# An audio tower's attention block: four of eight top-k masks and a weight conversion from VectorE to GpSimd, two products from GpSimd to VectorE, and a new instruction order on four engines

### Which function is being tuned?

```python
# x: (64, 250, 256)
h = einsum("bmi,oi->bmo", concat([mean_of_4_frames(x), fourier(pos)]), W) + b
n = layernorm(h)                                  # eps 1e-5, no weights
q, k, v = split(n @ w_qkv + b_qkv)                # 16 heads of 16
scores = einsum("bhnd,bhmd->bhnm", q, k) * 16 ** -0.5
mask = top_k(scores, int(0.1 * 63))               # 6 keys per query
attn = softmax(where(mask, scores, -1e9))
h = h + einsum("bhnm,bhmd->bhnd", attn, v) @ w_out + b_out
s = max(act_scale, 1e-5)
xi = clip(round(layernorm(h) / s), -127, 127)
h = h + (xi * s) @ (ternary_weight - 1).T + bias  # int32 weights of 0, 1, 2
```

### What was edited?

The masks of halves `01`, `0`, `1` and `2` go from one VectorE instruction each to eight GpSimd instructions each, one for each head. They no longer read the scores in PSUM: they compare the shifted scores `z` in SBUF with `gap`, the sixth largest minus the largest, which a small VectorE instruction makes. The exponential therefore writes a tile of its own, `ex`, instead of overwriting its input. The product of mask and exponential of both halves of tile 3 goes from GpSimd to VectorE. The ternary weight is converted by GpSimd, and the five small instructions on the quantisation scale stand behind the first `hn` on VectorE. A bank whose mask is GpSimd's is let go by `z` alone. The lists of all four engines are in a new order, with new banks of PSUM.

```diff
--- before.py
+++ after.py
@@ -45,32 +45,32 @@
 
 ORDERS = {
     "pool": """
-        frames:1 frames:11 frames:21 frames:31 hb:1 hb:0 hb:2 keep:0 keep:01 hb:3 keep:11 keep:1 keep:21 keep:2
-        keep:31 keep:3 h2b:0 h2b:1 h2b:2 h2b:3
+        frames:1 frames:11 frames:21 frames:31 hb:0 ffn:0 hb:1 mask:01 hb:2 keep:01 mask:0 keep:0 mask:1 hb:3
+        keep:11 keep:1 mask:2 keep:21 keep:2 h2b:0 h2b:1 h2b:2 h2b:3
     """,
     "act": """
-        pos:0 spread:0 spread:1 spread:3 spread:2 bk:0 lvar1:0 rstd1:0 hx:0 hnT:0 k:0 lvar1:1 q:0 rstd1:1 k:01
-        q:01 hx:1 v:0 hnT:1 lvar1:2 rstd1:2 q:1 hx:2 k:1 q:11 k:11 v:1 lvar1:3 hnT:2 rstd1:3 exp:0 exp:01 hx:3
-        k:2 q:2 hnT:3 k:21 q:21 exp:11 v:2 k:3 exp:1 q:3 k:31 q:31 pT:01 pT:11 exp:21 v:3 pT:0 exp:2 pT:1 ln:0
-        pT:21 rden:0 ln:1 exp:31 pT:2 rden:1 exp:3 ln:2 rden:2 lvar2:0 pT:31 rq:0 pT:3 lvar2:1 ln:3 rq:1 rden:3
+        pos:0 spread:1 spread:3 spread:2 spread:0 bk:0 lvar1:0 rstd1:0 hx:0 hnT:0 k:01 lvar1:1 q:01 rstd1:1 q:0
+        k:0 hx:1 v:0 hnT:1 lvar1:2 rstd1:2 q:11 k:11 hx:2 k:1 q:1 hnT:2 exp:01 v:1 lvar1:3 exp:0 rstd1:3 q:2 k:2
+        q:21 k:21 pT:01 hx:3 v:2 hnT:3 exp:11 exp:1 pT:0 k:3 q:3 q:31 k:31 ln:0 exp:21 rden:0 exp:2 pT:1 pT:11
+        v:3 pT:21 pT:2 exp:3 exp:31 ln:1 ln:2 rden:1 rden:2 pT:3 pT:31 lvar2:0 rq:0 ln:3 rden:3 lvar2:1 rq:1
         lvar2:2 rq:2 lvar2:3 rq:3
     """,
     "dve": """
-        frames:0 frames:01 st1:0 mv1:0 hn:0 frames:2 st1:1 mv1:1 frames:3 hn:1 st1:2 crow:0 mv1:2 ffn:0 max:01
-        hn:2 max:0 st1:3 mask:0 z:0 mv1:3 mask:01 z:01 hn:3 max:11 max:1 z:11 mask:1 z:1 mask:11 max:21 max:2
-        z:21 mask:21 mask:2 z:2 max:31 max:3 z:31 oT:0 mask:31 z:3 mask:3 h2:0 oT:1 st2:0 mv2:0 oT:2 h2:1 qf:0
-        st2:1 xi:0 mv2:1 h2:2 st2:2 xiT:0 qf:1 oT:3 mv2:2 y:0 xi:1 qf:2 h2:3 xiT:1 st2:3 xi:2 mv2:3 y:1 xiT:2
-        qf:3 xi:3 y:2 xiT:3 y:3
+        frames:0 frames:01 st1:0 mv1:0 hn:0 scl:0 st1:1 frames:2 mv1:1 hn:1 frames:3 st1:2 crow:0 mv1:2 max:01
+        hn:2 gap:01 z:01 max:0 st1:3 z:0 mv1:3 gap:0 max:1 max:11 hn:3 z:1 gap:1 mask:11 z:11 max:2 max:21 gap:2
+        z:2 z:21 mask:21 oT:0 max:3 max:31 mask:3 z:3 z:31 mask:31 keep:3 keep:31 oT:1 oT:2 h2:0 st2:0 mv2:0
+        h2:1 st2:1 qf:0 mv2:1 xi:0 oT:3 h2:2 qf:1 xiT:0 st2:2 h2:3 mv2:2 st2:3 xi:1 mv2:3 y:0 qf:2 xiT:1 qf:3
+        xi:2 xi:3 y:1 xiT:2 xiT:3 y:2 y:3
     """,
     "pe": """
-        warm:3@7 warm:2@6 warm:0@5 warm:1@4 pos:0@3 fill:4@0 tok:0@5 fill:4@0 tok:01@5 fill:1@0 crow:0@3<pos:0 fill:1@0 tok:1@4 fill:1@0 hnT:0@2 tok:11@4
-        qk:0@5<warm:0 tok:2@6 qk:01@2<hnT:0 tok:21@6 v:0@5<qk:0 hold:0@0 hnT:1@2<qk:01 s:0@3<crow:0,warm:1
-        tok:3@7 qk:1@2<hnT:1 tok:31@7 qk:11@5<v:0 v:1@6<warm:2 hnT:2@2<qk:1 hold:1@0<s:0 s:1@5<qk:11,v:1
-        qk:2@2<hnT:2 hnT:3@4<s:01 qk:21@3<s:01 v:2@7<warm:3 qk:3@2<qk:2 hold:2@3<qk:21,hnT:3 s:2@0<s:1
-        qk:31@7<v:2 pT:01@6<s:11 pT:11@2<qk:3 v:3@5<s:11 hold:3@6<pT:01,qk:31 pT:0@2<pT:11 s:3@0<s:21 pT:1@5<v:3
-        dn:0@4<s:2 pT:21@3<s:2 pv:0@2<pT:0 dn:1@5<pT:1 pT:2@4<dn:0 pv:1@3<pT:21 proj:0@2<pv:0 pv:2@5<dn:1
-        dn:2@4<pT:2 pT:31@7<s:3 proj:1@6<s:3 pT:3@4<dn:2 proj:2@5<pv:2 dn:3@7<pT:31 xiT:0@6<proj:1 pv:3@5<proj:2
-        ff:0@7<dn:3 proj:3@6<xiT:0 xiT:1@7<ff:0 fill:2@0 ff:1@7<xiT:1 xiT:2@6<proj:3 fill:2@0 ff:2@7<ff:1 xiT:3@6<xiT:2 fill:2@0 ff:3@7<ff:2
+        warm:0@7 warm:1@6 warm:2@5 warm:3@4 pos:0@3 fill:4@0 tok:0@7 fill:4@0 tok:01@7 fill:1@0 crow:0@3<pos:0 fill:1@0 tok:1@6 fill:1@0 hnT:0@2 tok:11@6
+        qk:01@7<warm:0 qk:0@2<hnT:0 tok:2@5 v:0@1 tok:21@5 hold:0@6<warm:1,qk:01 hnT:1@0 tok:3@4 s:0@1<v:0,qk:0
+        qk:11@0<hnT:1 qk:1@3<crow:0 tok:31@4 hnT:2@0<qk:11 v:1@5<warm:2 hold:1@0<hnT:2,s:01 s:1@2<s:01,qk:1
+        qk:2@7<s:0 qk:21@6<s:0 pT:01@5<v:1 v:2@7<qk:2 hnT:3@6<qk:21 hold:2@0<s:1 s:2@4<warm:3,pT:01 pT:0@7<v:2
+        qk:3@6<hnT:3 qk:31@3<s:11 dn:0@2<s:11 pT:11@7<pT:0 pv:0@6<qk:3 hold:3@0<s:2 pT:1@3<qk:31 s:3@4<s:21
+        v:3@2<dn:0 proj:0@3<pT:1 pT:21@7<pT:11 pT:2@2<v:3 pv:1@6<pv:0 dn:1@7<pT:21 dn:2@2<pT:2 pv:2@1<s:3
+        pT:3@0<s:3 pT:31@2<dn:2 proj:1@7<dn:1 dn:3@6<pv:1 pv:3@5<s:31 proj:2@7<proj:1 xiT:0@6<dn:3 proj:3@5<pv:3
+        ff:0@7<proj:2 fill:2@0 xiT:1@6<xiT:0 fill:2@0 ff:1@7<ff:0 xiT:2@6<xiT:1 xiT:3@5<proj:3 fill:1@0 ff:2@7<ff:1 ff:3@6<xiT:2
     """,
 }
 
@@ -148,7 +148,9 @@
         k = sb("k", [P, T, CH, 2, 2, 64])
         v = sb("v", [P, T, 2, PAIRS, 2, HD])
         top8 = sb("top8", [P, T, PARTS, HPP, 8])
-        e = sb("e", [P, T, PARTS, HPP, 64])
+        z = sb("z", [P, T, PARTS, HPP, 64])
+        ex = sb("ex", [P, T, PARTS, HPP, 64])
+        gap = sb("gap", [P, T, PARTS, HPP, 1])
         pr = sb("pr", [P, T, PARTS, HPP, 64])
         prT = sb("prT", [P, T, PARTS, RPP, CH, P])
         lden = sb("lden", [P, T, D])
@@ -233,7 +235,8 @@
         v_done = sem("v_done")
         s_ps = sem("s_ps")
         top8_done = sem("top8_done")
-        mask_done = sem("mask_done")
+        mask_done = {who: sem(f"mask_done_{who}") for who in ("dve", "pool")}
+        gap_done = sem("gap_done")
         z_done = sem("z_done")
         e_done = sem("e_done")
         p_done = [sems(f"p_done{i}_") for i in range(PARTS)]
@@ -261,10 +264,14 @@
         def keys(a, t, i):
             return a[:, t, i, :, 0:N]
 
+        def masked_by(t, i):
+            return "dve" if ("mask", t, i) in [s[:3] for s in order(ORDERS["dve"])] else "pool"
+
         def keep_top(eng, t, i):
-            eng.wait_ge(mask_done, turn("dve", "mask", t, i))
+            who = masked_by(t, i)
+            eng.wait_ge(mask_done[who], turn(who, "mask", t, i))
             eng.wait_ge(e_done, turn("act", "exp", t, i))
-            eng.tensor_tensor(keys(pr, t, i), keys(e, t, i), keys(pr, t, i),
+            eng.tensor_tensor(keys(pr, t, i), keys(ex, t, i), keys(pr, t, i),
                               ALU.mult).then_inc(p_done[i][t], 1)
 
         block = ctx.enter_context(nc.Block())
@@ -314,15 +321,29 @@
                 pool.wait_ge(hx_done, turn("act", "hx", t))
                 nc.gpsimd.tensor_tensor(hb[:, t, :], hx[:, t, :], b_attn[:, :], ALU.add).then_inc(hb_done, 1)
 
+            def mask_top(t, i):
+
+                pool.wait_ge(pr_cleared, 1)
+                pool.wait_ge(gap_done, turn("dve", "gap", t, i))
+                pool.wait_ge(z_done, turn("dve", "z", t, i))
+                for g in range(HPP):
+                    last = nc.gpsimd.tensor_scalar(pr[:, t, i, g, 0:N], z[:, t, i, g, 0:N], gap[:, t, i, g, :], None, ALU.is_ge)
+                last.then_inc(mask_done["pool"], 1)
+
             def kept(t, i):
                 keep_top(pool, t, i)
+
+            def ternary_weight(t, i):
+                pool.wait_ge(ffn_w_in, 16)
+                nc.gpsimd.tensor_scalar(ternT[:, :, :], tern_i[:, :, :], -1.0, None, ALU.add).then_inc(ternT_done, 1)
 
             def residual_2(t, i):
                 pool.wait_ge(rows_in, 16)
                 pool.wait_ge(h2_done, turn("dve", "h2", t))
                 nc.gpsimd.tensor_tensor(h2b[:, t, :], h2[:, t, :], b_ffn, ALU.add).then_inc(h2b_done, 1)
 
-            steps = {"frames": frames, "hb": residual_1, "keep": kept, "h2b": residual_2}
+            steps = {"frames": frames, "hb": residual_1, "mask": mask_top, "keep": kept, "h2b": residual_2,
+                     "ffn": ternary_weight}
             for name, t, i, _, _ in order(ORDERS["pool"]):
                 steps[name](t, i)
 
@@ -403,7 +424,7 @@
 
             def exp_all(t, i):
                 act.wait_ge(z_done, turn("dve", "z", t, i))
-                nc.scalar.activation(keys(e, t, i), keys(e, t, i), ACT.Exp, scale=SCALE).then_inc(e_done, 1)
+                nc.scalar.activation(keys(ex, t, i), keys(z, t, i), ACT.Exp, scale=SCALE).then_inc(e_done, 1)
 
             def copy_pT(t, i):
                 act.wait_ge(pT_ps, turn("pe", "pT", t, i))
@@ -443,10 +464,8 @@
                 dve.wait_ge(crow_ps, 1)
                 nc.vector.tensor_tensor(b_attn[:, :], in_psum("crow", 0)[:, 0:D], b_out, ALU.add).then_inc(b_attn_done, 1)
 
-            def ffn_constants(t, i):
+            def quantisation(t, i):
                 dve.wait_ge(tok_w_in, 16)
-                dve.wait_ge(ffn_w_in, 16)
-                nc.vector.tensor_scalar(ternT[:, :, :], tern_i[:, :, :], -1.0, None, ALU.add).then_inc(ternT_done, 1)
                 nc.vector.tensor_scalar(scl[:, 1:2], act_scale, EPS, F32_MAX, ALU.max, ALU.min)\
                     .then_inc(clamp_done, 1)
                 nc.vector.tensor_tensor(scl[:, 2:3], act_scale, act_scale, ALU.is_equal).then_inc(clamp_done, 1)
@@ -483,15 +502,21 @@
             def shift_scores(t, i):
                 dve.wait_ge(top8_done, turn("dve", "max", t, i))
                 nc.vector.tensor_tensor(
-                    keys(e, t, i).rearrange("p (r g) n -> p r g n", r=RPP), keys_in_psum(t, i),
+                    keys(z, t, i).rearrange("p (r g) n -> p r g n", r=RPP), keys_in_psum(t, i),
```

(15 more changed lines are left out.)

### What does the profiler show before the change?

One profiled execution on the slowest core, in us unless ns is written; L12 is line 12 of the kernel. 1 busy time (PEld: TensorE's weight loads), 2 busy tenths in 40 slices (PEclk: granted clock), 3 DMA queues, 4 the chain that ended last, 5 costly groups with the idle time before them and its releaser, 6 DMA issues.

```text
span 55.4 us, 1543 instructions; the slowest of 8 cores (54.6 to 55.4 us)
## 1 busy us (share of the span) xinstructions
PE 46.6 (84%) x539; PEld 30.6 (55%) x539; DVE 37.7 (68%) x139; ACT 32.3 (58%) x90; POOL 23.1 (42%) x32
## 2 busy tenths in 40 slices
PE   3999999998739999829998996999999997956800
PEld 2343343836727688708976884747758744531300
DVE  2040013433519899999999599899995999898530
ACT  4500394350964744999899989998947854212000
POOL 5920008620085940501991890863399352050000
PEclk9999999999999999999999999999999999999995
DMA  0699899999962000000000000000000000202112
GB/s 0 177 134 109 238 277 385 324 343 263 334 215 83 12 0 0 0 6 0 0 18 0 0 0 0 0 0 12 0 0 12 0 0 0 93 1 93 41 56 95
DMA packets 2642, 4.59 MB, mean 83 GB/s; under 512 B 299, under 2 KB 844, under 8 KB 2636
## 3 DMA queue, kind: packets, MB, share of 16 engines
q1 hardware_dynamic: 2636, 4.51, 28.3%
HBM read 3.99 MB, written 0.52 MB: 81 GB/s over the span
## 4 chain that ended last, share of the span: by engine, by line
PE 35%; DVE 19%; DMA 17%; SPq 14%; issue 7%; ACT 4%; DVEq 0%; ACTq 0%
DMA tern_i<-in_w_ffn 17%; SPq L277 9%; PE ps L629 8%; PE ps L703 7%; PE ps L670 6%; SPq L284 5%; DVE top L477 4%; PE ps L658 4%; PE ps L682 3%; DVE xiT L532 3%; PE ps L694 3%; PE ps L640 2%; ACT prT L410 2%; DVE ternT L449 2%; PE ps L710 2%
## 5 line engine op out<-in xcount | busy, mean ns | idle before, releaser
L267 POOL TENSOR_TENSOR pr<-e,pr 128x504 f32<-128x504 f32 x8 | 10.0, 1263 | 8.3 <-ACT e L406 5.1
L438 DVE TENSOR_REDUCE xsT<-X 128x128 f32<-128x512 f32 x4 | 2.7, 686 | 9.8 <-DMA X<-in_x 9.8
L477 DVE MAX8 top<-ps 128x8 f32<-128x63 f32 x64 | 8.8, 214 | 0.8 <-PE ps L658 0.8
L629 PE MATMUL ps<-hnT,wqk 128*128 128x128 f32 x64 | 8.9, 282 | 0.1
L629 PEld LDWEIGHTS ps<-hnT,wqk 128*128 128x128 f32 x64 | 7.9, 191 | 1.3 <-issue 1.0
L390 ACT ACTIVATE k<-ps,bk_par,tokc 128x128 f32<-128x128 f32 x16 | 6.5, 461 | 2.3 <-PE ps L629 2.2
L307 POOL TENSOR_TENSOR X<-X 128x256 f32<-128x256 f32 x4 | 2.9, 723 | 10.3 <-DMA X<-in_x 10.3
L604 PE MATMUL ps<-tokc,xsT 128*128 128x256 f32 x16 | 5.2, 405 | 1.3 <-POOL xsT L309 0.8
L485 DVE TENSOR_TENSOR e<-ps,top 128x504 f32<-128x504 f32 x8 | 5.4, 672 | 0.0
L670 PE MATMUL ps<-ident,pr 128*128 128x128 f32 x32 | 4.9, 280 | 0.5 <-ACT prT L410 0.5
L492 DVE TENSOR_TENSOR pr<-ps,top 128x504 f32<-128x504 f32 x8 | 5.3, 671 | 0.0
(11 more groups left out here) (65 smaller groups left out, 75.9 us busy)
## 6 DMA issues: line engine op xcount, KB each, us to landing
X<-in_x SPq DMA_DIRECT2D x8, 256.0 KB, 7.6
wqk<-in_w_qk SPq DMA_DIRECT2D x1, 512.0 KB, 8.4
out<-y SPq DMA_DIRECT2D x4, 128.0 KB, 1.7
tokc<-in_w_tok SPq DMA_DIRECT2D x1, 260.5 KB, 5.5
wo<-in_w_out SPq DMA_DIRECT2D x1, 256.0 KB, 6.4
wv<-in_w_v SPq DMA_DIRECT2D x1, 256.0 KB, 9.6
bias_rows<-in_rows SPq DMA_DIRECT2D x1, 256.0 KB, 9.2
tern_i<-in_w_ffn SPq DMA_DIRECT2D x1, 256.0 KB, 9.3
```

What stands on the lines that cost most here:

```text
L267: eng.tensor_tensor(keys(pr, t, i), keys(e, t, i), keys(pr, t, i), ALU.mult).then_inc(p_done[i][t], 1)
L477: last = nc.vector.max(out=top8[:, t, i, r * (HPP // RPP) + g, :], in_=keys_in_psum(t, i)[:, r, g, :])
L629: last = nc.tensor.matmul(chunks_in_psum("qk", t, c)[:, o, :], wqk[:, ci, at:at + P], hnT[:, t, ci, :], start=(ci == 0), stop=(ci == CH - 1))
```

### How long did it take before?

| what | value |
|---|---|
| measured time, median of 2 | 56.95 us (56.64 to 57.27) |
| time of the profiled execution | 57.1 us |
| its span on the slowest core (others) | 55.4 us (54.6 to 55.4) |
| PE busy | 46.6 us, 84% |
| DVE busy | 37.7 us, 68% |
| ACT busy | 32.3 us, 58% |
| POOL busy | 23.1 us, 42% |
| granted TensorE clock, cores | 0.983 to 1.000 |

### What did the forecast say?

VectorE and TensorE together bound the kernel from 18.4 us; VectorE's net 1.0 + 0.5 + 2.4 - 1.5 = 2.4 us, perhaps half let through, takes 1.2 us off 56.95: 55.7 us, range 54.4 to 57.5.

### What happened to the run time?

The kernel now needs 9.1% more time.

| | before | after |
|---|---|---|
| time, median | 57.16 us (56.64 to 58.23, 10 runs) | 62.86 us (61.91 to 63.16, 11 runs) |
| ratio | 1 | 1.091, 95% interval 1.084 to 1.098 |
| span of the slowest core | 55.4 us | 60.7 us |

The change costs 9.1%. The page of the kernel after: busy time of each engine, then the two lines of the 40 slices that differ most (GpSimd's, with a stretch of nines in the middle, and the granted clock of TensorE), and the chain that ended last.

A forecast was written before the change was run, and what follows sets the result against it.

The forecast's parts named there:

- The price of a GpSimd mask: GpSimd, masks in front of products: about 0.25 us for 63 columns, so 2.0 us a mask.
- It has room, and most of the longer path stays hidden: GpSimd, 42% busy: score to probability about 2 us longer for tiles 0 to 2, mostly hidden by TensorE's other tiles.
- The other side: GpSimd masks at 3.6 us, 22 us of work in about 20, TensorE waits: 58.5 us; slower by over 2% 0.19.
- Half of VectorE's relief as gain: VectorE's net relief of 2.4 us, of which TensorE, almost full, lets perhaps half through: 1.2 us off.
- The earlier start: VectorE, maxima of tile 0: start at 20.30 us moves up by at least 1.0 us.
- The normalised tile 1: VectorE, no longer behind the reduction that waited 1.79 us for input: may give half a microsecond more to TensorE.

The follow-up runs named there:

- 9.9 us of masks: Changed kernel with its four GpSimd masks in four forms (8 x 63 against gap, 8 x 63 against constant, 8 x 16, one of 504): 59.42 us in one run.

### Why was the prediction wrong?

The main cause of the measured outcome, 62.86 us against 57.16, is that four masks of eight small instructions keep GpSimd busy for 13.3 us in the middle of the kernel, where it then works without a pause from about 19 to 44.2 us and TensorE waits 6.2 us for its products. With the same four masks as one instruction each (5.9 us) the kernel took 56.48 us, with the masks back on VectorE and everything else as changed 56.46 us, and with the masks alone moved, in the old orders, 66.15 us. The forecast was 55.7 us with a range to 57.5. Two of its steps failed, the price of a mask and the room for it on GpSimd.

**The price of a GpSimd mask: the first step that failed.** The prediction took 0.25 us for an instruction of 63 elements and so 2.0 us a mask. An instruction takes 0.442 us and starts 0.42 us after the one before, so a mask takes 3.34 us: 13.3 us for four instead of 8. The 0.25 us was about half of the 0.453 us that 128 elements took in the profile before, as if nearly the whole time went with the elements. The same profile had the means to see that it doesn't (a group of GpSimd: busy us, mean ns of one, idle before):

```profile
L307 POOL TENSOR_TENSOR X<-X 128x256 f32<-128x256 f32 x4 | 2.9, 723 | 10.3 <-DMA X<-in_x 10.3
```

256 elements took 0.723 us, so (0.723 - 0.453) / 128 = 2.1 ns an element and 0.18 us of fixed cost, which makes 0.32 us for 63 elements and 2.5 us a mask. That still misses what only a run with comparisons of 16, 63 and 504 elements showed, for this kind of instruction: about 0.28 us fixed with the threshold read from memory, of which some 70 ns are that operand. The Trainium skill, "GPSIMD Engine Reference", section 3.1, gives about 2.6 cycles at 1.2 GHz an element for an addition of two tensors and names two software hops at the dispatch of each instruction. By its figure an element is an estimated 2.17 ns; the trace agrees, with 2.1 ns. As the best case of a tight loop that section gives about 1.8 cycles, an estimated 1.5 ns. The masks, with one tensor as input, take 2.6 ns, and the measurement decides.

**"It has room, and most of the longer path stays hidden": the second step that failed.** The prediction read the room from GpSimd's share of the whole span (42% busy), which counts the time before the first scores, when GpSimd can't work on masks at all. From where the first mask can begin to the end of the last product, the run with the masks back on VectorE has 6.5 us of idle time on GpSimd (busy 8.93 of 15.39 us). In the same orders 5.9 us of masks cost nothing, 9.9 us put the last product 3.3 us later and the time at 59.42 us, and 13.3 us put it 6.7 us later and the time at 62.86 us. From the last product to the end of the span it was 16.5 us in all three. So this step fails by itself: even the 8 us assumed would have stood 1.5 us over the room, which makes an estimated 58 us (56.46 and 1.5), slower and not faster, and outside the range.

**The other side was named, at too low a price.** The prediction's rival priced a mask at 3.6 us, saw GpSimd's work in the middle exceed its stretch and TensorE wait, and gave 58.5 us. The mechanism is the one that happened, with 3.34 us a mask. Its work of 22 us was right, too: four masks, six products and two residual sums (0.73 us each) took 22.1 us, from 22.13 to 44.20 us. The stretch was what it had wrong, about 20 us where 15.4 us are free of loss: without the masks the last product ends at 37.5 us. So 6.7 us are lost and not 2.

**Half of VectorE's relief as gain: not tested.** The forecast let half of VectorE's net relief of 2.4 us through, 1.2 us. Beside the masks on GpSimd no such gain could show. The run with one instruction each has four masks less on VectorE than the run with the masks back, and both took the same time, 56.48 and 56.46 us. But the four small instructions that make the thresholds took 2.3 us of VectorE there, 0.17 to 1.08 us each, instead of the 0.8 us in the kernel after, so VectorE was busy 37.3 us against 37.6 us and had next to no relief. Each of the long ones ended together with a sum or product of two tensors on GpSimd.

**The earlier start: right, and worth little.** The first maxima were to start at least 1.0 us earlier. Over the eight cores they start at 18.57 us (median) instead of 19.72, 1.1 us earlier. The normalised tile 1, forecast to gain half a microsecond from standing ahead of the reduction that waits for input, comes at 15.33 us instead of 16.56. On the two slowest cores the maxima start at 19.68 us instead of 20.30, as the slowest core after was late from its first tile on (normalised at 12.46 us, and at 11.04 on the median core). The first maxima of core 3, before and after:

```profile
19.90 1.13 DVE L477 MAX8 top<-ps 128x8 f32<-128x63 f32 x8
```
```profile
18.73 1.14 DVE L496 MAX8 top<-ps 128x8 f32<-128x63 f32 x8 [0.57 <-PE ps L684]
```

The maxima no longer stand behind the weight and the constants, but wait 0.57 us for their scores. How little this brings, even with all else but the masks, shows the run with the masks back on VectorE: its first maxima start at 18.66 us (median), and the kernel is 1.0% faster than before.

**What is left open.** Everything but the masks is worth 1.0% together (ratio 0.990, interval 0.985 to 0.995). Which part of it earns that, the orders, the weight conversion, the constants or the two products on VectorE, was not tried.

### What carries over to other kernels?

When work moves to GpSimd, count instructions first and elements second: take the fixed cost from two rows of different size, and know that one large instruction (1.55 us for 504 elements here) can replace eight small ones (3.35 us) in this form only where they share their scalar operand. A comparison of two tensors, with the threshold repeated along the keys as VectorE's mask has it, would be one instruction as well (a product of two tensors of 504 elements took 1.26 us); it was not tried. Set the moved work against the idle time of the stretch between its first input and its last reader, not against the share of the span, since here, once GpSimd had no pause left, nearly every further microsecond of it came out at the end. And before forecasting a gain from relieving an engine, price what comes back in place of the work: four small gaps took VectorE 0.8 us in one run and 2.3 us in another, by what GpSimd did beside them.

### What did the runs show of the hardware?

A GpSimd comparison of one tensor with a per-partition threshold costs about 0.28 us and 2.6 ns an element; a constant in place of the threshold saves about 70 ns, a quarter of the fixed part. The forecast had 0.25 us for 63 elements.

A small VectorE instruction with two operands in SBUF (128 x 8 elements) took 0.15 to 0.24 us beside the small comparisons of GpSimd, and 0.49, 0.54 and 1.08 us beside its sums and products of two tensors, in the run with one GpSimd instruction for a mask; the last two ended within 0.03 us of GpSimd's instruction. The kernel before has it once as well: one of the constants took 0.62 us and ended at 20.01 us, GpSimd's residual sums ended at 19.99, and in the kernel after the same constant took 0.15 us.

The wait for GpSimd also cost TensorE its clock for a while. Windows of the kernel after (window, length, busy time of PE, PEld, DVE, ACT and POOL, granted clock):

```profile
35.00:37.00 2.00, 0.15 (x4) 0.00 (x0) 0.00 (x0) 2.00 (x7) 2.00 (x3) 1.00 0.00 0
37.00:38.00 1.00, 0.62 (x3) 0.65 (x4) 0.00 (x0) 0.41 (x1) 1.00 (x2) 0.61 0.00 0
38.00:39.00 1.00, 1.00 (x27) 0.67 (x29) 0.00 (x0) 0.00 (x0) 1.00 (x3) 0.50 0.00 0
...
41.00:42.00 1.00, 1.00 (x32) 0.85 (x16) 0.60 (x5) 0.65 (x2) 1.00 (x3) 1.00 0.00 0
```

TensorE did nothing from 35.16 to 37.38 us, and then worked at 0.50, the level of 1.2 GHz instead of 2.4: four transposes took 1.09 us at 37.38 us and take 0.63 us at full clock. The Trainium skill, "TensorE: Matmul & The Clock Gate", part 1, has the array fall to 1.2 GHz when it is idle; the trace agrees, with 0.50. A pause of 2.01 us before 32.17 us had left the clock at 1.00. The lower clock is a consequence of the waits, and it did not lengthen the kernel: GpSimd worked on without a pause until 44.20 us, the clock was back by 41 us, and from the last product to the end of the span it took 16.5 us, as in the runs with 5.9 and 9.9 us of masks, whose slowest cores had a granted clock of 1.00.
